# Two banks for turned affinities, three for centring, and another order on VectorE and TensorE in the joined norm and router

**Profiler page.** The page is one execution under the profiler, slowest core; times in us unless marked ns, Lnnn a source line. Parts: engine busy times, 40 slices in busy tenths (PEclk is TensorE's granted clock), DMA queues, the critical chain, the costliest instruction groups (busy, mean ns, idle before and its releaser), DMA issues. The chain is left out here.

```text
span 997.7 us, 24320 instructions
## 1 busy us (share of the span) xinstructions
PE 908.7 (91%) x6862; PEld 810.6 (81%) x6862; DVE 664.6 (67%) x2473; ACT 652.0 (65%) x2226; POOL 641.5 (64%) x654
## 2 busy tenths in 40 slices
PE   6999979999999999999967657898998999989987
PEld 5777759999999999999943226897997988989987
DVE  2565557777777777777723595677676776757766
ACT  1333359998999998999947514564665655656655
POOL 1454447888877888777821556576675785867656
PEclk9999989999999999999989767999999999999999
DMA  9767414433333433333232112233232323323322
GB/s 349 251 213 247 160 55 125 130 125 110 110 115 125 137 113 109 110 118 121 89 118 113 73 43 70 102 125 130 98 128 99 121 104 122 136 73 122 129 99 95
DMA packets 31545, 124.95 MB, mean 125 GB/s; under 512 B 3698, under 2 KB 15242, under 8 KB 27018
## 3 DMA queue, kind: packets, MB, share of 16 engines
q1 hardware_dynamic: 28568, 117.41, 34.2%
q10 hardware_dynamic: 2802, 5.52, 1.5%
HBM read 117.28 MB, written 5.64 MB: 123 GB/s over the span
## 5 line engine op out<-in xcount | busy, mean ns | idle before, releaser
L1344 POOL TENSOR_TENSOR hidden_lo<-hidden,hidden_hi 128x384 fp32r<-128x384 f32 x216 | 240.9, 1116 | 120.7 <-ACT hidden_hi L1455 119.1
L721 ACT ACTIVATE probs<-probs,neg_max 128x144 f32<-128x144 f32 x576 | 230.9, 405 | 2.4 <-DVE neg_max L813 2.3
L1513 DVE TENSOR_TENSOR silu<-silu,gates 128x384 f32<-128x384 f32 x192 | 126.1, 657 | 97.9 <-ACT silu L1441 48.7
L1441 ACT ACTIVATE silu<-g_ps 128x384 f32<-128x384 f32 x216 | 105.3, 488 | 85.4 <-PE g_ps L1383 83.6
L1455 ACT ACTIVATE hidden_hi<-hidden 128x384 fp32r<-128x384 f32 x216 | 113.2, 524 | 66.2 <-DVE hidden L1484 60.4
L627 PEld LDWEIGHTS attn_ps<-k_sb,y 128*128 128x128 f32 x1024 | 137.5, 192 | 7.2 <-issue 0.4
L627 PE MATMUL attn_ps<-k_sb,y 128*128 128x144 f32 x1024 | 143.0, 288 | 0.0
L563 POOL TENSOR_TENSOR probs<-probs,inv_sum 128x1152 f32<-128x1152 f32 x64 | 135.2, 2112 | 0.0
L813 DVE CUSTOM_DVE_ANT_0 probs<-attn_ps,bias 128x144 f32<-128x144 f32 x512 | 126.9, 299 | 11.7 <-PE attn_ps L627 10.9
L1484 DVE TENSOR_TENSOR hidden<-silu,u_ps 128x384 f32<-128x384 f32 x216 | 119.6, 554 | 19.2 <-POOL hidden_lo L1344 5.1
L721 ACT ACTIVATION_READ_ACCUMULATOR probs<-probs,neg_max 128x1 f32 x576 | 110.4, 192 | 0.0
(11 more groups left out here) (191 smaller groups left out, 2071.8 us busy)
## 6 DMA issues: line engine op xcount, KB each, us to landing
bias<-cb_dram SPq DMA_DIRECT2D x32, 1152.0 KB
gates<-gates_dram SPq DMA_DIRECT2D x48, 768.0 KB, 4.0
patches<-xp SPq DMA_DIRECT2D x32, 858.0 KB, 4.6
bias_rest<-cb_dram SPq DMA_DIRECT2D x64, 72.0 KB
inv_all<-rows_dram SPq DMA_DIRECT2D x6, 768.0 KB, 4.0
out<-resid ACTq DMA_DIRECT2D x6, 768.0 KB, 4.5
gu_raw<-egu_t SPq DMA_DIRECT2D x1, 2176.0 KB, 8.2
down_raw<-ed_t SPq DMA_DIRECT2D x1, 1088.0 KB, 10.4
```

What stands on the lines that cost most here:

```text
L721: a = act.activation(probs[:, par, m, t, :], probs[:, par, m, t, :], ACT.Exp, bias=neg_max[:, par, m, t:t + 1], scale=-1.0, accum_out=row_ ...
L1344: pool.tensor_tensor(hidden_lo[:, s, :], hidden[:, s % 2, :], hidden_hi[:, s, :].bitcast(F32), ALU.subtract).then_inc(hidden_split, 1)
L1513: dve.tensor_tensor(silu[:, s % 2, :], silu[:, s % 2, :], gates[:, bass.ds(b + s * XC, XC)], ALU.mult).then_inc(gates_free if last else ga ...
```

**Starting point.**

| what | value |
|---|---|
| time, median of three runs | 1003.22 us (1003.14 to 1004.84) |
| the profiled execution's own time | 1000.65 us |
| its span in the profile | 997.7 us |
| PE busy (TensorE matmul) | 908.7 us, 91% |
| PEld busy (TensorE weight load) | 810.6 us, 81% |
| DVE busy (VectorE) | 664.6 us, 67% |
| ACT busy (ScalarE) | 652.0 us, 65% |
| POOL busy (GpSimd) | 641.5 us, 64% |
| granted TensorE clock, mean | 0.964 of full speed |
| stretch 580 to 600 us: DVE, PE, ACT, POOL busy | 18.21, 11.08, 2.27, 13.29 us of 20 |

**Reference program.**

```python
# h: (64, 144, 128) tokens; h = tokens + attention(norm(h)) before this
def _layernorm(x, axis=-1, eps=1e-05):
    m = jnp.mean(x, axis=axis, keepdims=True)
    v = jnp.var(x, axis=axis, keepdims=True)
    return (x - m) / jnp.sqrt(v + eps)

h = h + ffn(_layernorm(h))

# in ffn, for the tokens xf:
    logits = xf @ gate_w.T                      # 16 experts
    affinity = jax.nn.sigmoid(logits)
    routing_scores = affinity + expert_bias
    _, sel = jax.lax.top_k(routing_scores, TOP_K)   # TOP_K = 3
    sel_aff = jnp.take_along_axis(affinity, sel, axis=1)
    gating = sel_aff / (sel_aff.sum(axis=-1, keepdims=True) + 1e-09)
    # every expert's SwiGLU of xf, weighted by gating, plus a shared SwiGLU
```

**Modification.** The buffer for turned affinities gets a second bank, used by turns, so that turning step i waits for the choice of step i-2 and not of step i-1; the centring buffer gets a third bank. TensorE computes the logits of step k before it turns back the inverted roots of step k+2. VectorE does all four scalings of a step and then the scores and maxima (`best`) before the roots' inverse; the choice (`pick`) follows the inverse, and the copy of the turned-back rows (`store_rows`) comes last in a turn.

```diff
--- before.py
+++ after.py
@@ -885,6 +885,7 @@
             W = E + 8
             CHUNKS = [0, 4, 8, 12, NE]
             BY_POOL = (1, 3)
+            CEN2 = 3
             sq = sb4("sq2", [D, SPANS, XC])
             std = sb4("std", [128, XC])
             inv_std = sb4("inv_std2", [128, BLOCKS, SPANS])
@@ -905,10 +906,10 @@
             inv = sb4("inv", [128, 2, Q])
             gate = sb4("gate", [128, 2, Q, E])
             gate_t_sb = sb4("gate_t_sb", [128, 2, 2, 128])
-            cen_ps = ctx.enter_context(nc.psum_tensor("cen2_ps", [D, 2, 512], F32))
+            cen_ps = ctx.enter_context(nc.psum_tensor("cen2_ps", [D, CEN2, 512], F32))
             var_ps = ctx.enter_context(nc.psum_tensor("var2_ps", [128, 512], F32))
             logit_ps = ctx.enter_context(nc.psum_tensor("logit_ps", [128, 512], F32))
-            aff_ps = ctx.enter_context(nc.psum_tensor("aff_ps", [128, 512], F32))
+            aff_ps = ctx.enter_context(nc.psum_tensor("aff_ps", [128, 2, 512], F32))
             gate_ps = ctx.enter_context(nc.psum_tensor("gate_ps", [128, 512], F32))
 
 
@@ -954,8 +955,8 @@
 
                 return 0 <= i < STEPS
 
-            def aff_of():
-                return aff_ps[:, 0:XC].rearrange("p (b c e) -> p b c e", b=BLOCKS, c=SPANS)[:, :, :, 0:E]
+            def aff_of(i):
+                return aff_ps[:, i % 2, 0:XC].rearrange("p (b c e) -> p b c e", b=BLOCKS, c=SPANS)[:, :, :, 0:E]
 
             def by_block(t):
                 return t.rearrange("p (b c) e -> p b c e", c=SPANS)
@@ -964,8 +965,8 @@
             def _(pe):
                 def centring(i, c):
                     n = i * SPANS + c
-                    after(pe, copied, n - 1)
-                    pe.matmul(cen_ps[:, n % 2, 0:XC], centre[:, :].bitcast(F32), resid[:, span(n)],
+                    after(pe, copied, n - CEN2 + 1)
+                    pe.matmul(cen_ps[:, n % CEN2, 0:XC], centre[:, :].bitcast(F32), resid[:, span(n)],
                               start=True, stop=True).then_inc(centred, 1)
 
                 def variance(i):
@@ -1002,9 +1003,9 @@
 
                 def turn_affinities(i):
                     pe.wait_ge(aff_t_ready, i + 1)
-                    after(pe, picked_ready, i)
+                    after(pe, picked_ready, i - 1)
                     for b in range(BLOCKS):
-                        mm = pe.transpose(aff_ps[:, bass.ts(b, 128)], aff_t[:, i % 2, bass.ts(b, 128)], eye[:, :])
+                        mm = pe.transpose(aff_ps[:, i % 2, bass.ts(b, 128)], aff_t[:, i % 2, bass.ts(b, 128)], eye[:, :])
                     mm.then_inc(aff_ready, 1)
 
                 def count(i):
@@ -1036,10 +1037,11 @@
                         turn_roots(k + 2)
                     if has(k + 3):
                         centring(k + 3, 3)
+                    if has(k):
+                        logits(k)
                     if has(k + 2):
                         turn_back(k + 2)
                     if has(k):
-                        logits(k)
                         turn_affinities(k)
 
             @block.scalar
@@ -1049,8 +1051,8 @@
                     act.wait_ge(centred, n + 1)
                     if c not in BY_POOL:
                         after(act, var_ready, i)
-                        act.activation(sq[:, c, :], cen_ps[:, n % 2, 0:XC], ACT.Square)
-                    act.activation(xn[:, span(n)], cen_ps[:, n % 2, 0:XC], ACT.Copy).then_inc(copied, 1)
+                        act.activation(sq[:, c, :], cen_ps[:, n % CEN2, 0:XC], ACT.Square)
+                    act.activation(xn[:, span(n)], cen_ps[:, n % CEN2, 0:XC], ACT.Copy).then_inc(copied, 1)
 
                 def root(i):
                     act.wait_ge(var_ready, i + 1)
@@ -1145,7 +1147,7 @@
 
                 def best(i):
                     dve.wait_ge(aff_ready, i + 1)
-                    dve.tensor_tensor(by_block(score[:, i % 2, :, 0:E]), aff_of(),
+                    dve.tensor_tensor(by_block(score[:, i % 2, :, 0:E]), aff_of(i),
                                       eb_sb[:, :].unsqueeze(1).unsqueeze(1).broadcast_to([128, BLOCKS, SPANS, E]),
                                       ALU.add).then_inc(score_ready, 1)
                     dve.wait_ge(score_ready, i + 1)
@@ -1165,7 +1167,7 @@
                     dve.wait_ge(left_ready, i + 1)
                     after(dve, gate_ready, i - 1)
                     after(dve, gate_turned, i - 1)
-                    dve.scalar_tensor_tensor(by_block(picked[:, i % 2, :, :]), by_block(left[:, :, 0:E]), LOWEST, aff_of(),
+                    dve.scalar_tensor_tensor(by_block(picked[:, i % 2, :, :]), by_block(left[:, :, 0:E]), LOWEST, aff_of(i),
                                              ALU.is_le, ALU.mult).then_inc(picked_ready, 1)
                     dve.wait_ge(picked_ready, i + 1)
                     dve.tensor_reduce(total[:, :], picked[:, i % 2, :, :], AX.X, ALU.add).then_inc(total_ready, 1)
@@ -1181,18 +1183,16 @@
                 dve.wait_ge(score_clear, 1)
                 for k in range(-2, STEPS + 1):
                     if has(k):
-                        scale(k, 0)
-                        scale(k, 1)
+                        for c in range(SPANS):
+                            scale(k, c)
+                    if has(k - 1):
+                        best(k - 1)
                     if has(k + 2):
                         inverse(k + 2)
-                    if has(k):
-                        scale(k, 2)
-                        scale(k, 3)
+                    if has(k - 1):
+                        pick(k - 1)
                     if has(k + 2):
                         store_rows(k + 2)
-                    if has(k - 1):
-                        best(k - 1)
-                        pick(k - 1)
                 dve.wait_ge(gate_stored, STEPS)
                 counts = gate_ps[0:1, COUNT_AT:COUNT_AT + STEPS * E].rearrange("o (i e) -> o i e", e=E)
                 dve.scalar_tensor_tensor(bits[:, :, :], counts, 0.0,
```

**Outcome.** New time over old: 0.9894, so faster.

The changed kernel took 993.5 us (median of 4 runs, 992.3 to 994.92), the kernel before in the same comparison 1004.03 us (1003.14 to 1005.59). The ratio is 0.9894, 95% interval 0.9874 to 0.9914: about 10.5 us faster. The profiled execution of the changed kernel took 992.3 us, its span is 990.5 us.

A forecast was written before the change was run, and what follows sets the result against it. No engine is full in the joined norm and router; a loop over its six steps sets the stage. 8.7 + 1 - 1 = 8.7 us off 1003.2 gives 994.5 us, range 991.5 to 999.0.

The forecast's parts named there:

- 2.9 us less from the inverse to the end of the choice, in each of three turns: Norm and router loop, VectorE: inverse to end of choice about 3.4 in place of 6.3 us; three times, 8.7 us.
- The second bank is worth 1 us once: TensorE's centring goes ahead of the choice: at most 4.4 us once, counted as 1 us since GpSimd's gates and squares end last.
- 1 us given back by scalings that run beside GpSimd, and by TensorE at a granted clock of 0.70: Norm and router: 1 us loss for scalings now beside GpSimd and for TensorE's granted clock of 0.70 from 560 to 580 us.
- The later row copy is hidden: VectorE's row store, moved behind the choice, costs nothing because GpSimd's gates and squares last longer.
- The strongest way to a slower kernel: Granted clock falls earlier, TensorE's loop links double, experts' first 20 us stay low: near 1006 us; slower by over 0.2%: 0.05.
- The two terms of 1 us: Norm and router: 1 us gained once by the second affinity bank, 1 us given back for scalings beside GpSimd and TensorE's clock.

**Why the prediction was right.**

The main cause of the measured outcome is VectorE's order. In the six-step loop the roots' inverse, the rest of VectorE's turn up to the end of the top-3 choice, GpSimd's gates and square, TensorE's next variance and ScalarE's next root follow one another. Before, two scalings, the row copy and the maxima lay between the inverse and the choice; the change moved the maxima and the scalings to where VectorE had idled 6.60, 7.55 and 3.90 us, and the row copy behind the choice. With the new order alone, on the old banks, the way from the third inverse to the experts' stage took 60.37 us, against 60.29 us with the whole change and 68.78 us before. With the maxima alone put back behind the inverse the three stretches with a choice became 1.57, 1.56 and 1.61 us longer, so the maxima are worth 4.7 of the 8.5 us. The rest goes to the scalings, the row copy and TensorE's own new order (logits ahead of the turned-back roots), which were not tried apart: TensorE kept its new order in every kernel that had VectorE's. The traces bound it. In the last stretch VectorE's idle time until its last choice is 0.20 us in the trace of before and none in that of after, so the 4.44 us won there can be read from VectorE's own rows. In the two stretches before it 4.05 us were won, 3.13 us of them with the maxima, and 0.9 us is left for the scalings, the row copy and TensorE's order together, less what the held-up gates cost.

Apart from this, the third centring bank saved 0.77 us while the loop filled, between the first centring and the first inverse: 10.04 us with two banks in two kernels, 9.27 us with three in three kernels and 9.62 us in a fourth.

The steps of the prediction:

- **2.9 us less from the inverse to the end of the choice, in each of three turns.** Right for two turns, 3.33 us where it had been 6.28 us, 2.95 us less. Too small for the third: 3.32 us where it had been 7.08 us, 3.76 us less, because two scalings had taken 1.74 us there and not 0.96 us. That 2.9 us is paid in full in each of three stretches, 8.7 us, came out for the sum, with some luck, and not stretch by stretch: 2.76, 1.29 and 4.44 us.
- **The second bank is worth 1 us once, because GpSimd's gates and square end last.** Right when tried alone: with the banks alone the stage was 1.3 us shorter, 1.06 us of it in the interval meant, and the time was 1003.24 us against 1003.31 us. Wrong as a term of the sum: together with the new order the banks added 0.08 us from the third inverse on. The choice now ends ahead of the sigmoid (picked starts 2.11 us after the inverse, the sigmoid's affinities are turned 2.99 us after it), so the second bank has nothing left to wait for, and the term counted a gain that the first one had already taken. What the banks did give, 0.77 us, came from the third centring bank and ahead of the first inverse, where the prediction put nothing.
- **1 us given back by scalings that run beside GpSimd, and by TensorE at a granted clock of 0.70.** The clock hardly moved (0.67 from 560 to 580 us). Of the scalings: the right pair of engines, the wrong one of the two. The scalings got faster (24 of them took 13.2 us in place of 16.0 us in the stage), and GpSimd was the one held up: its gates took 2.56 us in place of 0.70 us in three turns. In the stretch from 558.01 to 568.08 us this ate most of the gain: the choice ended 2.95 us earlier after the inverse, the gates only 1.08 us (5.97 us after it, in place of 7.05 us). In the last stretch, where no variance waits for the gates, the faster scalings were a gain: 1.94 us for four in place of 3.00 us, 1.06 us of the 4.44 us; the rest, 1.74 us for two scalings and 1.6 us for the maxima, is work that had been done ahead of the last inverse. With VectorE waiting for the gates they took 0.51 us, but the scalings took 3.89 us, and the stage was 70.99 us in place of 71.22 us, a difference too small to tell from noise.
- **The later row copy is hidden.** Right: the variance waited for gates and squares, and the copy at 549.00 us was over at 549.48 us, well ahead of them. The rows arrived in time for the scalings, which start right behind the copy with no idle time.
- **The strongest way to a slower kernel, a clock that falls earlier and stays down.** It did not come. The granted clock was 0.96 in the stretch from the fourth to the fifth inverse where it had been 0.89, 0.67 and 0.68 in the next, 0.62 and 0.60 in the last. In the kernel where VectorE waits for the gates it did fall earlier, to 0.73 in the first of these, and the centring there took 2.77 us in place of 1.46 us; in the next stretch it was 1.00. So the clock can cost about a microsecond here, and differs between kernels in both directions.

The predicted time was 994.5 us, the measured one 993.5 us. That they lie so close is in part luck. The timed gain was 10.5 us (8.6 to 12.7 us) where 8.7 us were forecast, and the kernel before took 0.8 us more in this comparison than the 1003.2 us from which the forecast was counted. In the traces the stage gave 8.49 us and the filling ahead of it 0.77 us; 8.49 us is so near to 8.7 us because the second stretch gave 1.3 us and the third 4.4 us where 2.9 us was counted for each. The two terms of 1 us, one for the bank and one against the scalings and the clock, cancelled in the sum, and neither came about as told.

**What to carry to other kernels.**

In a software-pipelined loop across engines, look at what an engine does between the instruction that it waited for longest and the last result that the next turn needs: work of another step found there is paid for (1.6 us of maxima cost 1.6 us in each of three turns), and ahead of the wait it is free, as far as the idle time reaches. A second buffer and a shorter way to the producer can be two cures for one wait; count the gain once, and ask who waits next when it is gone. Measure from the loop's first work and not from its first result, or a gain in the filling is missed, as here 0.77 us of the third bank. When an engine's work moves, look also at what now runs beside GpSimd: here a 0.7 us instruction became one of 2.56 us, and it stood on the loop.

**What the runs showed of the hardware.**

VectorE and GpSimd did not slow each other in a fixed proportion here; in some overlaps nearly the whole cost fell on one of them. Four scalings, products of two 128x384 operands in SBUF, took 1.94 us with GpSimd's gates beside them; then the gates (128x192, 0.51 us alone) took 2.56 us and ended 0.4 us behind the last of them. The row copy that ran as the gates began did not hold them: with VectorE waiting for the gates the copy ran beside them too (from 547.45 us, the gates from 547.61 us), and they took 0.51 us. The Trainium skill, SBUF — State Buffer, section SBUF: two separate sides, says that a VectorE instruction with two SBUF inputs and a GpSimd instruction that reads SBUF exclude each other, and that the one that starts first holds the shared ports for the whole instruction. That one of them blocks, the trace agrees with (1.94 us for the scalings, 2.56 us for the gates); but here the gates' record begins at 549.17 us, 0.25 us ahead of the first scaling at 549.42 us, and they were held through all four scalings, not through one instruction. In the records the start alone did not tell the winner.

Nor did nearly the same offsets always give the same winner. Ahead of the third inverse, GpSimd squares a span while VectorE goes from the row copy to the scalings. In the changed kernel, timeline of all engines:

```profile
531.72 0.55 DVE L1140 COPY inv_rows<-var_ps 4x384 f32<-4x384 f32 x1 [0.74 <-PE var_ps L991]
531.95 0.83 POOL L1103 TENSOR_TENSOR sq<-xn 128x384 f32<-128x384 f32 x1 [1.42 <-ACT xn L1055]
532.19 2.41 DVE L1145 TENSOR_TENSOR xn<-xn,inv_all 128x384 f32<-128x384 f32 x4
```

In the kernel with the new order and the old banks, the same view:

```profile
532.38 0.55 DVE L1140 COPY inv_rows<-var_ps 4x384 f32<-4x384 f32 x1 [0.74 <-PE var_ps L991]
532.62 2.87 POOL L1103 TENSOR_TENSOR sq<-xn 128x384 f32<-128x384 f32 x1 [1.42 <-ACT xn L1055]
532.86 1.94 DVE L1145 TENSOR_TENSOR xn<-xn,inv_all 128x384 f32<-128x384 f32 x4
...
535.63 0.81 PE L978 MATMUL var_ps<-sq,mean_cols 128*32 128x384 f32 x2 [1.22 <-POOL sq L1103]
```

The offsets agree within 0.01 us, 0.23 or 0.24 us from copy to square and 0.24 us from square to scaling, and the square took 0.83 us in one and 2.87 us in the other, where the next variance had to wait 1.22 us for it and the third inverse came 2 us later. The kernel with the maxima behind the inverse showed the 2.87 us too, and the kernel in which VectorE waits for the gates showed 0.83 us at offsets of 0.24 and 0.24 us (copy at 530.16, square at 530.40, scalings at 530.64 us). One trace of each kernel cannot say whether this is chance or fixed in each kernel; it is left open. For the new order it means that placing all four scalings right behind the row copy has a hazard of some 2 us, beside its gain of 8.5 us.
